# Identity transposes on TensorE in the gaps ahead of eight stages of a four-layer graph network

**Profile.** The page is one execution under the profiler, slowest core; times in us unless marked ns, Lnnn a source line. Parts: engine busy times, 40 slices in busy tenths (PEclk is TensorE's granted clock), DMA queues, the critical chain, the costliest instruction groups (busy, mean ns, idle before and its releaser), DMA issues. The chain is left out here.

```text
span 3230.0 us, 39942 instructions
## 1 busy us (share of the span) xinstructions
PE 2995.9 (93%) x15295; PEld 2212.6 (69%) x15295; DVE 2618.6 (81%) x3440; ACT 2023.5 (63%) x1917; POOL 263.7 (8%) x448
## 2 busy tenths in 40 slices
PE   6899999999978999995999996999999978999995
PEld 6533333333336888884788876888888867999994
DVE  5899999999966776775777747888888858899997
ACT  1599999999942221213444427888888835666665
POOL 0000000000025111110000010010010000000003
PEclk9999999999989999998999998999999989999997
DMA  7211110000015677767333317677676651998995
GB/s 270 102 68 42 52 51 9 17 17 9 9 63 184 231 279 274 284 236 292 108 120 130 112 61 303 243 270 270 240 273 251 257 198 39 330 312 314 316 311 179
DMA packets 158012, 575.03 MB, mean 178 GB/s; under 512 B 17467, under 2 KB 31507, under 8 KB 142848
## 3 DMA queue, kind: packets, MB, share of 16 engines
q1 hardware_dynamic: 132160, 430.75, 36.7%
q0 software_dynamic: 22784, 136.49, 12.0%
q10 hardware_dynamic: 2880, 5.24, 0.5%
HBM read 368.71 MB, written 203.70 MB: 177 GB/s over the span
## 5 line engine op out<-in xcount | busy, mean ns | idle before, releaser
L584 PE MATMUL bank<-dist,HA 128*65 128x512 f32 x1500 | 577.4, 542 | 0.0
L1561 PE MATMUL bank<-pt,HA 128*128 128x256 f32 x1936 | 504.2, 380 | 0.0
L584 PEld LDWEIGHTS bank<-dist,HA 128*65 128x65 f32 x1500 | 205.9, 138 | 358.5 <-issue 333.4
L1480 DVE COPY pt<-bank 128x512 f32<-128x512 f32 (+1 forms) x440 | 264.7, 632 | 112.5 <-PE bank L1545 110.2
L1561 PEld LDWEIGHTS bank<-pt,HA 128*128 128x128 f32 x1936 | 328.1, 191 | 23.4
L1882 DVE TENSOR_TENSOR w<-w,whi 128x1024 fp32r<-128x1024 f32 (+1 forms) x264 | 296.8, 1133 | 44.3 <-ACT whi L1845 38.9
L1545 PE MATMUL bank<-idt,v 128*128 128x128 f32 x1936 | 301.3, 276 | 31.6 <-ACT pt L1434 16.8
L548 ACT ACTIVATE dist<-dist 128x1408 f32<-128x1408 f32 (+1 forms) x250 | 323.5, 1322 | 3.0
L1845 ACT ACTIVATE whi<-w 128x1024 fp32r<-128x1024 f32 (+1 forms) x264 | 257.4, 987 | 105.8 <-DMA w<-weights 91.0
L1545 PEld LDWEIGHTS bank<-idt,v 128*128 128x128 f32 x1936 | 243.6, 142 | 95.5 <-ACT pt L1434 24.0
L1811 PE MATMUL bank<-whi,EH 128*128 128x256 f32 x968 | 283.2, 293 | 11.8 <-DMA common<-in_dec_w 7.1
(11 more groups left out here) (232 smaller groups left out, 6098.2 us busy)
## 6 DMA issues: line engine op xcount, KB each, us to landing
weights<-pt SPq DMA_DIRECT2D x220, 512.0 KB, 3.8
w<-weights SPq DMA_DIRECT2D x176, 512.0 KB, 6.9
w<-weights SPq DMA_DIRECT2D x88, 384.0 KB, 5.0
at<-in_adj_tiles SPq DMA_DIRECT2D x22, 1408.0 KB, 8.3
rows<-in_adj_rows SPq DMA_DIRECT2D x22, 1408.0 KB, 7.2
HB<-in_adj_rows POOLq DMA_DIRECT2D x22, 1354.0 KB, 7.1
rows_low<-HB POOLq DMA_DIRECT2D x22, 1354.0 KB, 5.2
rows<-rows_low POOLq DMA_DIRECT2D x22, 1354.0 KB, 7.7
```

Of the source, the lines that this page charges most:

```text
L584: mm = pe.matmul(sums_bank(hh, k)[0:FW, 0:hi - a * P], HA[0:P, m, (hp * 2 + hh) * FW:(hp * 2 + hh + 1) * FW], d[:, a * P:hi], start=(m == ...
L1480: dve.tensor_copy(dst, src).then_inc(kept_dve, 1)
L1561: t = pe.matmul(acc_t[n % 2][:, 0:P2], HA[:, m, h * D3:(h + 1) * D3], pt[n % 2][:, m, :, :].rearrange("p r n -> p (r n)"), start=(m == 0), ...
```

**Starting point.**

| what | value |
|---|---|
| median of 3 runs | 3233.45 us (3228.3 to 3234.29) |
| span of the profiled execution | 3230.0 us |
| TensorE busy (matmuls) | 2995.9 us, 93% of the span |
| VectorE busy | 2618.6 us, 81% |
| ScalarE busy | 2023.5 us, 63% |
| granted clock, 2626 to 2628 us (ahead of the encoder's product) | 0.50 |
| granted clock, 1030 to 1035 us (ahead of layer 1's aggregation) | 0.80 |
| granted clock, 3182 to 3184 us (last stage) | 0.50 |
| granted clock, 200 to 1000 us | 0.99 |

**Reference program.**

```python
x = _layernorm(x + _L0_gnn_ref(x, adj, ...))   # 8 heads: exp(-(s_i - t_j)^2) on edges, normalised, @ features
x = _layernorm(x + _L1_gnn_ref(x, adj, ...))   # adj @ (x W) + b
x = _layernorm(x + _L2_gnn_ref(x, adj, ...))   # masked softmax of leaky scores, @ (x fc_w + fc_b)
x = _layernorm(x + _L3_gnn_ref(x, adj, adj, ...))
# layer 3: 4 heads, attention softmax(adj * sigmoid(f1_i + f2_j)) on edges;
# encoder: att @ (x W), batch norm, elu(x @ enc_W.T + b) + x, batch norm
# decoder: att @ emb, @ W.T, elu, elu(y @ dec_W.T + b) + y, batch norm
```

**Modification.** A helper puts n transposes of the identity matrix into a PSUM bank (or a part of it) that nothing uses at that moment. Nothing reads the result, and no semaphore is raised. It is called at nine places, with 30 to 150 transposes each. At one of them TensorE first waits until 17 of the 24 pieces of the product before are written.

```diff
+        def fill(pe, into, n):
+
+            for _ in range(n):
+                pe.transpose(into[:, 0:P], idt[:, :], idt[:, :])
...
+                    fill(pe, bank[0], 50)
                     turn_next(0)
+                    fill(pe, bank[0], 30)
                     for j in range(T):
                         if j + 1 < T:
                             turn_next(j + 1)
...
+                    fill(pe, acc[0], 60)
                     pair_loop(pe, body, first=True)
                     tail(T - 1, 1, 0)
...
+                    fill(pe, sc, 150)
                     for o in OPENING:
                         j, g = int(o[1]), int(o[2])
...
                     for g in range(NG):
                         spread_scores(pe, g, lambda t: f3[:, 1, 1, t:t + 1], 4 * T)
+                    fill(pe, small, 60)
                     pe.wait_ge(pad_zero, len(v))
...
+                    fill(pe, bank[0], 150)
                     pe.wait_ge(c_in, 32)
                     for c, (a, b) in enumerate(CHUNKS):
...
                             t.then_inc(z_done, 1)
+                    pe.wait_ge(h_ready, KT * NCH - 7)
+                    fill(pe, bank[0], 40)
                     pe.wait_ge(h_ready, KT * NCH)
...
+                    fill(pe, bank[4], 50)
                     for n in range(HEADS):
                         for x in range(NPC):
                             attend(n, x)
...
+                    fill(pe, bank[7], 50)
                     for t in range(T):
                         if t % 4 == 0:
                             pe.wait_ge(y_act, KT * (t // 4 + 1))
```

**Effect.** The edit cost 0.71% of the run time.

The changed kernel takes 3254.05 us (median of 5, 3252.98 to 3256.2) against 3233.45 before: 1.0071 times as long, 95% interval 1.0059 to 1.0083, so 20.6 us slower. The forecast was slower, at 3243 us, 3233 to 3250. The profiled execution has a span of 3254.3 us against 3230.0.

The account below looks back on a forecast made before the run. The prediction saw TensorE idle at stage boundaries, then starting at half clock, with in-order fills at risk of overrunning. Terms +7 +4.5 +1.5 -2.2 -1 gave about +10 us: 3243 us, range 3233 to 3250.

Parts of the forecast that it names:

- a fill which outlasts its gap delays the work behind it: Encoder product: 150 transposes end some 9.5 us late, about +7 us; last stage: 50 end 5 us late, +4.5 us.
- the 60 transposes ahead of the aggregation win 2.2 us: Layer 1's aggregation: 60 transposes at about 0.11 us fit into 8.6 us and keep the clock up, 2.2 us less.
- the 40 ahead of the embedding product win 1 us: Ahead of the embedding product: the 40 transposes give a gain of about 1 us.
- layer 2's opening loses 1.5 us: Layer 2's opening: 150 transposes for a gap of about 15 us; DMA and VectorE also limit behind it, +1.5 us.
- the other fills do nothing: Remaining fills: they end in a wait, or work paced by VectorE and ScalarE follows; effect nothing.
- The way named to the other side: Clock high from the first fill, 150 end within 3 us of the work, stages start warm: about 3228 us; faster 0.08.

**Why the prediction was right about the sign and wrong about the size.**

The forecast was 3243 us, 10 us slower; the change made the kernel 20.6 us slower (3254.05 against 3233.45 us). The 20.6 us have two causes. The larger is that three fills outlast their gaps: by the traces 6.7 us in the encoder, 4.5 in the last stage and about 4 in layer 2's opening, 15 us together. With 48 transposes ahead of the aggregation in both, the kernel took 3246.18 us with the three long fills and 3230.61 with them cut to 22, 22 and none.

The second cause is the main one of what the forecast missed: the transposes moved all later instructions of TensorE, so that its 16 KB instruction loads fell elsewhere among the data transfers, and in every fourth tile of layer 1's aggregation, from the eighth on, a store of 1.4 MB landed up to 2.3 us late. With 48 transposes instead of 60 ahead of it, so that 256 instructions stand ahead in all, the stage took 449.5 us instead of 461.1 (449.6 before the change) and the kernel 7.9 us less. With 12 transposes alone in the kernel before, 24 instructions, the stage took 455.8 us and the kernel 6.1 us more. What it costs differs between executions: the stage was 11.5 us longer in the profiled execution of the changed kernel, and 6.6 us longer in that of a kernel with the same instructions up to there. An estimate from the runs is 6 us for the position and 15 for the overruns.

- **That a fill which outlasts its gap delays the work behind it: right, in both places and in size.** Ahead of the encoder's product 150 transposes were expected to take 19 us in a gap of 8.9, for +7 us; they took 18.6 and the stage grew by 6.7. In the last stage 50 were expected to take 8 us in a gap of 3, for +4.5; they took 8.0 and it grew by 4.5. With 22 and none in their place the stages took 102.2 and 49.6 us, as before (102.0 and 49.6). By the forecast's own numbers (2633.2 and 19 us, against 2642.1) the first product comes 10.1 us late and not the 9.5 that it states; 9.7 were measured. What made this right was to count the gap from the first instruction of the stage on another engine, not from TensorE's wait of 21.45 us, most of which lies before the engines meet.
- **That the 60 transposes ahead of the aggregation win 2.2 us: wrong, the step that failed.** It took a fill that ends in time as harmless and warm. The warmth did not last in the changed kernel: the fill ended 2.9 us before the work, the work itself began with pauses, and the clock fell 2 us after the first matmul. The second output tile began 1.2 us later than before; in one other execution with the same fill the clock stayed up, and it began 0.9 us earlier, so that even then less than half of the 2.2 was won. With 48 transposes the stage won nothing (449.5 us, 449.6 without). And the fill was not harmless: the term was +11.5 us in the profiled execution, and 6 to 8 by whole kernels, instead of -2.2. Of the 11.5, 4.8 us are longer pauses of TensorE ahead of its transposes of the normalised tile (17.0 us in all instead of 12.2). Most of the rest is the clock: it fell behind three of the four pauses that the late stores made, with means of 0.85, 0.91 and 0.91 in stretches of 20 us, which is 13 us at half clock and up to 6.6 us lost.
- **That the 40 ahead of the embedding product win 1 us: over-sized.** From the first matmul of that product to the next stage it took 23.2 us with them, 23.6 before and 23.2 in a kernel without any fill there: 0.4 us at most.
- **That layer 2's opening loses 1.5 us: right in kind, under-sized.** The forecast let DMA and VectorE hide most of the delay. The 150 transposes end at 1509.3, 18.7 us after the stage's start against 14.9 for the first real transpose before, and the fourth output tile comes 4.0 us later (90.1 against 86.1 us into the stage), at a pace of 18.9 us a tile that no kernel makes up. The stage's length was only 0.5 us longer in the two traces because the one of before had longer tiles behind that point: 343.8 us from the fourth to the last tile, against 340.3.
- **That the other fills do nothing: nearly.** The decoder's stage was 1.8 us longer, but it was 1.7 us longer too in a kernel without any fill in it. Layer 1's projection, with 80 transposes, took 94.4 to 95.2 us in five kernels and 95.8 and 96.0 in the two without: about 1 us was won there.
- **The way named to the other side, a clock that is high from the first fill on,** did not happen: the first transposes of a fill behind a pause of several microseconds run at half clock (8.0 us for 50 in the last stage).

Shown by runs: that the position, not the number or the warmth of the transposes, decides whether the aggregation is longer (two positions were run, a multiple of 256 instructions and 24 beyond it), and that the overruns make the rest. Only read from the traces: that the instruction load delays one DMA engine and through it store, layer norm, TensorE and clock. For this the load stands at the start of three of the four late stores; the fourth was late with its load at the same place as before (5.1 against 5.0 us after the issue), and that stays open. A run in which the row loads were issued by another engine, meant to cut that chain, took 3263.35 us with a new wait of up to 4.4 us per tile for the row's load, and decides nothing.

**What to carry to other kernels.**

Filler work for an in-order engine has to fit between the moment the engines meet and the moment the work is ready, not into the wait that the trace shows for the engine; count its first transposes at the low clock (50 took 8.0 us in the last stage, about 6 at the high clock's 0.115 us each). A warm clock pays little where the work then pauses or another engine sets the pace: with all fills cut to size the kernel took 3230.6 us against 3231.2. And in a long unrolled kernel with a loop that has little slack, a change of a few instructions can move time in a later stage; before explaining such a difference by the change's purpose, run it with the same position (a multiple of 256 instructions) and run a position change alone.

**What the runs showed of the hardware that was not expected.**

- TensorE's instructions come over the same DMA engines as the data: 16 KB packets of 0.9 to 1.8 us in this stage, three in four tiles. Where one began 0.3 to 1.2 us after a 1.4 MB store was issued, GpSimd waited 5.6 to 7.2 us for the store instead of about 5, and in the one looked at closely a single DMA engine finished 2.5 us behind the others. Where it began 0.1 us after the issue, and was over before the store's packets began, the wait was 5.3 us.
- A shift of 24 instructions moved one of three such loads by about 5 us (from 5.7 to 0.6 us after the store's issue) and the two others by about 1 us or less in most tiles. Why not all alike was not looked into.
- In a stage that is otherwise full, pauses of TensorE of 2.66, 2.47, 2.44, 2.27, 2.11 and 2.01 us went each with a fall of the clock to 1.2 GHz, for about 7 us with the first and 3 to 4 with the others; pauses of 2.41, 2.16, 1.83, 1.76 and 1.09 us did not. The length of a pause alone did not decide it.
